# A four-layer graph network on one core: batch normalisation applied on DVE, ReLUs ahead of the square roots, GpSimd's work reordered, and edge tiles spread among the transposes

## The edit

- Layer 2's normalisation: the application `y = r*scale - shift` moves from ACT to DVE, right behind the scale and shift; ACT does the ReLU of block m+1 before the square root of block m.
- POOL: chunk 1 of `dst_hot` goes to DVE; the low parts of `wr` and `wl` and of the mean matrix come ahead of the scaling of chunks 1 and 2; of `w3` POOL makes two of four low parts, after the third layer norm's split, and DVE the other two. Behind the second layer norm POOL has nothing until then.
- PE: edge tiles are placed one at a time between the transposes of layer 2's output (3 before, 3 between, 11 behind; 5 before and 11 behind in the kernel before), one tile fewer ahead of the second norm's transposes; the last projection runs pass by pass over the three output pieces instead of piece by piece, with the pass on `w3`'s low part last.
- Layer 1: the score vectors are written in all three slots by one set of matmuls with 48 columns (`SC = 3 * SV`), where sets of 4 columns were written before; the row of reciprocal degrees is made after the transposes; `cnt_mean` on DVE moves behind `xT_low`; two of ACT's splits of `wl` move ahead.

```diff
     HALF = H // 2
     SW = 10 * H
     SV = 2 * H
+    SC = 3 * SV
     ZB = 4
     PIECES = [(0, 0, D, 6), (1, 0, D // 2, 7), (1, D // 2, D, 0)]
     CGB = 0
...
             nc.gpsimd.tensor_scalar(mask[:], cnt_T[:], 0.0, NO_EDGE, ALU.is_equal, ALU.mult).then_inc(S["mask_ok"], 1)
             pool.wait_ge(S["mask_ok"], 1)
-            def low_weights(raw, part, high_ok, low_ok, steps=1, first=0):
-                for k in range(first, KT):
+            def low_weights(raw, part, high_ok, low_ok, steps=1, first=0, last=KT):
+                for k in range(first, last):
                     pool.wait_ge(S[high_ok], min(k + 1, steps))
                     nc.gpsimd.tensor_tensor(part[1][:, k], raw[:, k], part[0][:, k].bitcast(F32), ALU.subtract).then_inc(S[low_ok], 1)
                     pool.wait_ge(S[low_ok], k + 1)
...
             scaled = [0]
             pool.wait_ge(S["ln1_h_dve"], 1)
             pool.wait_ge(S["counts_pe"], NT)
-            pool.wait_ge(S["dstw_ok"], 1)
-            scaled_part(dst_hot, dst_hot, ew_scale, "dstw_ok", 1)
+            low_weights(wr_s, wr_part, "wr_hi", "wr_lo", KT, last=2)
+            low_weights(wl_s, wl_part, "wl_hi", "wl_lo", KT, last=3)
+            low_weights(wr_s, wr_part, "wr_hi", "wr_lo", KT, first=2)
+            low_weights(wl_s, wl_part, "wl_hi", "wl_lo", KT, first=3)
+            pool.wait_ge(S["mat_hi"], 1)
+            nc.gpsimd.tensor_tensor(mat_part[1][:], cnt_mean[:], mat_part[0][:].bitcast(F32), ALU.subtract).then_inc(S["mat_lo"], 1)
+            pool.wait_ge(S["mat_lo"], 1)
             pool.wait_ge(S["srclo_ok"], 1)
             scaled_part(src_lo, src_hot, ew_lo, "srclo_ok", 1)
             pool.wait_ge(S["srchi_ok"], 1)
             scaled_part(src_hot, src_hot, ew_hi, "srchi_ok", 1)
+            pool.wait_ge(S["dstw_ok"], 2)
             scaled_part(dst_hot, dst_hot, ew_scale, "dstw_ok", 2)
             scaled_part(src_lo, src_hot, ew_lo, "srclo_ok", 2)
             scaled_part(src_hot, src_hot, ew_hi, "srchi_ok", 2)
-            low_weights(wr_s, wr_part, "wr_hi", "wr_lo", KT)
-            pool.wait_ge(S["mat_hi"], 1)
-            nc.gpsimd.tensor_tensor(mat_part[1][:], cnt_mean[:], mat_part[0][:].bitcast(F32), ALU.subtract).then_inc(S["mat_lo"], 1)
-            pool.wait_ge(S["mat_lo"], 1)
-            pool.wait_ge(S["h_lo"], NT)
-            low_weights(wl_s, wl_part, "wl_hi", "wl_lo", KT)
-            low_weights(w3_s, w_part, "w3_hi", "w3_lo", KT)
+            pool.wait_ge(S["h_lo"], 2 * NT)
+            for k in range(2):
+                pool.wait_ge(S["w3_hi"], KT)
+                nc.gpsimd.tensor_tensor(w_part[1][:, k], w3_s[:, k], w_part[0][:, k].bitcast(F32), ALU.subtract).then_inc(S["w3_lo"], 1)
+                pool.wait_ge(S["w3_lo"], k + 1)
         @block.scalar
...
             first_deviation(1)
             layernorm_act(1)
+            split_wl(1, 3)
             for j in range(2):
                 act.wait_ge(S["h1T_pe"], j + 1)
                 nc.scalar.activation(xT_part[0][:, 2 * j:2 * j + 2, :], halves(4 + j), ACT.Relu).then_inc(S["h1T_hi"], 1)
...
             act.wait_ge(S["tuT_pe"], 1)
             nc.scalar.copy(tuT[:], bank[3][0:SW, 0:N]).then_inc(S["tuT_ok"], 1)
             split_wr(2, 4)
+            split_wl(3, 4)
             act.wait_ge(S["cntmean_ok"], 1)
             nc.scalar.copy(mat_part[0][:], cnt_mean[:]).then_inc(S["mat_hi"], 1)
...
                     leaky_scores(h + 1)
                 exponentials(h)
             nc.scalar.activation(warm[:], eps_s[:], ACT.Sqrt).then_inc(S["warm_ok"], 1)
-            split_wl(1, KT)
             first_deviation(2, 2)
             layernorm_act(2)
...
                 nc.scalar.copy(w_part[0][:, k], w3_s[:, k]).then_inc(S["w3_hi"], 1)
             act.wait_ge(S["srclo_ok"], 3)
             low_tiles(9, 13)
-            def normed_features(m):
-                act.wait_ge(S["bnsh_ok"], m + 1)
-                nc.scalar.activation(y_s[:, m, :], r_s[:, m, :], ACT.Identity, bias=bn_sh[:, m:m + 1], scale=bn_sc[:, m:m + 1]
-                                     ).then_inc(S["y_ok"], 1)
-            for m in range(KT):
+            def rectified_features(m):
                 act.wait_ge(S["l2_pe"], m + 1)
                 nc.scalar.activation(r_s[:, m, :], bank[4 + m][:, 0:N], ACT.Relu,
                                      bias=cols_s[:, CGB + m:CGB + m + 1]).then_inc(S["relu_ok"], 1)
+            def feature_deviation(m):
                 act.wait_ge(S["bn_ok"], m + 1)
                 nc.scalar.activation(bn_sd[:, m:m + 1], bn2[:, m, 1:2], ACT.Sqrt, bias=eps_s[:, 0:1]).then_inc(S["bnsd_ok"], 1)
-                if m:
-                    normed_features(m - 1)
-            normed_features(KT - 1)
+            rectified_features(0)
+            for m in range(KT):
+                if m + 1 < KT:
+                    rectified_features(m + 1)
+                feature_deviation(m)
             first_deviation(3)
             layernorm_act(3)
...
             layernorm_dve(1, relu=False)
-            dve.wait_ge(S["rdegb_pe"], 1)
-            dve.wait_ge(S["cnt_act"], NT)
-            nc.vector.tensor_tensor(cnt_mean[:], cnt[:], bank[1][:, 0:N].unsqueeze(1).broadcast_to([P, NT, N]), ALU.mult
-                                    ).then_inc(S["cntmean_ok"], 1)
+            target_part(1)
             dve.wait_ge(S["v_pe"], 1)
             dve.wait_ge(S["v_zero"], 1)
-            v_ps = bank[3][:, 0:KT * SV].rearrange("p (k c) -> p k c", k=KT)
-            nc.vector.tensor_copy(v_slot[:, 0:KT, 0:4:2, :], v_ps.unsqueeze(2).broadcast_to([P, KT, 2, SV])).then_inc(S["v_hi"], 1)
+            v_ps = bank[3][:, 0:KT * SC].rearrange("p (k s c) -> p k s c", k=KT, c=SV)
+            vb_ps = bank[3][0:1, KT * SC:KT * SC + SV]
+            nc.vector.tensor_copy(v_slot[:, 0:KT, 0:4:2, :], v_ps[:, :, 0:2, :]).then_inc(S["v_hi"], 1)
             dve.wait_ge(S["ld_rows"], 16)
-            nc.vector.tensor_tensor(vb_s[:], bank[3][0:1, KT * SV:(KT + 1) * SV], ab_b[0:1], ALU.add).then_inc(S["vb_ok"], 1)
+            nc.vector.tensor_tensor(vb_s[:], vb_ps, ab_b[0:1], ALU.add).then_inc(S["vb_ok"], 1)
             dve.wait_ge(S["v_hi"], 1)
-            nc.vector.tensor_tensor(v_slot[:, 0:KT, 4, :], v_ps, v_slot[:, 0:KT, 0, :].bitcast(F32), ALU.subtract).then_inc(S["v_lo"], 1)
+            nc.vector.tensor_tensor(v_slot[:, 0:KT, 4, :], v_ps[:, :, 2, :], v_slot[:, 0:KT, 0, :].bitcast(F32), ALU.subtract
+                                    ).then_inc(S["v_lo"], 1)
             dve.wait_ge(S["vb_ok"], 1)
             nc.vector.tensor_copy(v_slot[0:1, KT, 0:4:2, :], vb_s[:].unsqueeze(1).broadcast_to([1, 2, SV])).then_inc(S["v_hi"], 1)
             dve.wait_ge(S["v_hi"], 2)
...
                 dve.wait_ge(S["h1T_hi"], j + 1)
                 nc.vector.scalar_tensor_tensor(out=xT_part[1][:, 2 * j:2 * j + 2, :], in0=halves(4 + j), scalar=0.0,
                                                in1=xT_part[0][:, 2 * j:2 * j + 2, :].bitcast(F32), op0=ALU.max, op1=ALU.subtract).then_inc(S["h1T_lo"], 1)
+            dve.wait_ge(S["rdegb_pe"], 1)
+            dve.wait_ge(S["cnt_act"], NT)
+            nc.vector.tensor_tensor(cnt_mean[:], cnt[:], bank[1][:, 0:N].unsqueeze(1).broadcast_to([P, NT, N]), ALU.mult
+                                    ).then_inc(S["cntmean_ok"], 1)
             dve.wait_ge(S["tuT_ok"], 1)
             nc.vector.tensor_tensor(tuT[32:64], bank[3][32:64, 0:N], tuT[32:64].bitcast(F32), ALU.subtract).then_inc(S["tuT_lo"], 1)
...
                 one = slice(m, m + 1)
                 then(nc.vector.reciprocal(bn_rs[:, one], bn_sd[:, one]))
                 then(nc.vector.tensor_tensor(bn_sc[:, one], bn_rs[:, one], cols_s[:, CGB + KT + m:CGB + KT + m + 1], ALU.mult))
-                nc.vector.scalar_tensor_tensor(out=bn_sh[:, one], in0=bn2[:, m, 0:1], scalar=bn_sc[:, one],
-                                               in1=cols_s[:, BTC + m:BTC + m + 1], op0=ALU.mult, op1=ALU.subtract, reverse1=True
-                                               ).then_inc(S["bnsh_ok"], 1)
+                then(nc.vector.scalar_tensor_tensor(out=bn_sh[:, one], in0=bn2[:, m, 0:1], scalar=bn_sc[:, one],
+                                                    in1=cols_s[:, BTC + m:BTC + m + 1], op0=ALU.mult, op1=ALU.subtract))
+                nc.vector.tensor_scalar(y_s[:, m, :], r_s[:, m, :], bn_sc[:, one], bn_sh[:, one], ALU.mult, ALU.subtract
+                                        ).then_inc(S["y_ok"], 1)
             for m in range(KT):
                 dve.wait_ge(S["relu_ok"], m + 1)
...
             dve.wait_ge(S["mat_hi"], 2)
             nc.vector.scalar_tensor_tensor(out=mat_part[1][:], in0=halves(2), scalar=2.0 ** -LIFT, in1=mat_part[0][:].bitcast(F32),
                                            op0=ALU.mult, op1=ALU.subtract).then_inc(S["mat_lo"], 1)
+            for n in (2, 3):
```

(57 more changed lines are left out.)

## The computation

```python
h = max(layernorm(x), 0); x = x + L0(h)   # x@W+b, 3 diffusion steps with the symmetric adjacency, relu
h = max(layernorm(x), 0); x = x + L1(h)   # graph attention, 8 heads: scores, softmax over the sources of a target, sum
h = max(layernorm(x), 0); x = x + L2(h)   # below
h = max(layernorm(x), 0); x = x + L3(h)   # below

# L2: mean over neighbours, two projections, batch normalisation over the nodes
mean_nb = segment_sum(x[src], dst) / max(deg, 1)
h = relu(mean_nb @ W_l.T + b_l + x @ W_r.T)
mu = mean(h, axis=0); var = mean((h - mu) ** 2, axis=0)
out = (h - mu) * rsqrt(var + eps) * gamma + beta
# L3: weighted sum over edges, then a projection
msgs = x[col] * edge_weight[:, None]
agg = segment_sum(msgs, row)            # row = src, col = dst
out = agg @ weight.T
```

## The kernel as it stood

| | |
|---|---|
| median of 3 runs | 109.03 us (108.86 to 109.56) |
| profiled execution: its own time / its span | 107.73 us / 105.9 us |
| busy: PE, DVE, ACT, POOL | 95.0, 77.5, 63.3, 50.3 us |
| POOL scales edge chunks 1 and 2 | 32.87 to 49.6 us of the span |
| POOL `wr_low` (x4), then `mat_low` | from 49.68 for 5.34 us, from 55.09 for 1.27 us |
| POOL `wl_low` (x4), then `w_low` for layer 3 (x4) | from 64.91 for 7.15 us, from 72.14 for 7.99 us |
| second layer norm, h ready for the transposes | at 63.2 us |
| PE: projections of layer 2 | 67.83 to 79.1 us |
| batch normalisation, first statistics to last application | 78.91 to 86.90 us |
| last aggregation / last projection | from 94.60 for 3.13 us / from 97.73 for 5.66 us |

### Its profile

The page is one execution under the profiler, slowest core; times in us unless marked ns, Lnnn a source line. Parts: engine busy times, 40 slices in busy tenths (PEclk is TensorE's granted clock), DMA queues, the critical chain, the costliest instruction groups (busy, mean ns, idle before and its releaser), DMA issues.

```text
span 105.9 us, 1838 instructions
## 1 busy us (share of the span) xinstructions
PE 95.0 (90%) x657; PEld 75.2 (71%) x657; DVE 77.5 (73%) x190; ACT 63.3 (60%) x142; POOL 50.3 (47%) x48
## 2 busy tenths in 40 slices
PE   5999998999999999799899999999998339979990
PEld 2476772753499666688799879999996126859890
DVE  3899989899766739999967789944994459922241
ACT  3869628679273797999994187894106556523100
POOL 6008998007005999999992004999992000000000
PEclk9999999999999999999999999999999985999999
DMA  2999999950000000000000000000000000000013
GB/s 56 312 311 415 350 385 391 381 216 4 3 0 0 0 6 0 0 0 0 0 0 6 0 0 0 0 9 0 0 3 0 0 0 0 6 0 0 0 66 132
DMA packets 5001, 8.08 MB, mean 76 GB/s; under 512 B 1152, under 2 KB 1408, under 8 KB 4992
## 3 DMA queue, kind: packets, MB, share of 16 engines
q1 hardware_dynamic: 4704, 7.44, 20.0%
q10 hardware_dynamic: 288, 0.52, 1.6%
HBM read 7.44 MB, written 0.52 MB: 75 GB/s over the span
## 4 chain that ended last, share of the span: by engine, by line
PE 40%; DVE 28%; ACT 15%; POOL 7%; issue 3%; DMA 2%; DVEq 0%; ACTq 0%; POOLq 0%
PE banks L876 12%; POOL ew_hi L274 7%; PE banks L1124 5%; ACT src_lo L378 5%; DVE prod L711 4%; PE banks L955 4%; PE banks L1060 4%; DVE src_hot L575 4%; PE banks L911 3%; PE banks L990 3%; DVE dst_hot L569 2%; DVE src_hot L569 2%; ACT l_normed L505 2%; DMA edges_i<-in_edges 2%; DVE src_lo L575 2%
## 5 line engine op out<-in xcount | busy, mean ns | idle before, releaser
L876 PE MATMUL banks<-src_hot,dst_hot 128*128 128x256 f16 x68 | 17.1, 289 | 0.0
L876 PE MATMUL banks<-src_lo,dst_hot 128*128 128x256 f16 x68 | 17.0, 287 | 0.0
L307 POOL TENSOR_TENSOR wl_low<-w_l2l,wl_high 128x512 fp32r<-128x512 f32 x4 | 6.9, 1730 | 8.8 <-issue 8.5
L274 POOL CAST ew_hi<-ew_man 128x34 f16<-128x34 f32 x1 | 7.2, 7152 | 5.9 <-DVE ew_exp L607 5.9
L378 ACT ACTIVATE src_lo<-src_hot,ew_lo 128x256 f16<-128x256 f16 x16 | 7.3, 575 | 2.6 <-POOL ew_scale L280 2.6
L859 PEld LDWEIGHTS banks<-dst_hot,src_hot 128*128 128x128 f16 x68 | 6.6, 98 | 3.1 <-DVE src_hot L569 1.3
L859 PE MATMUL banks<-dst_hot,src_hot 128*128 128x256 bf16 x68 | 8.7, 278 | 0.1
L313 POOL TENSOR_TENSOR dst_hot<-dst_hot,ew_scale 128x512 bf16<-128x512 bf16 x5 | 5.2, 1046 | 7.3 <-DVE h L549 7.0
L876 PEld LDWEIGHTS banks<-src_hot,dst_hot 128*128 128x128 bf16 x68 | 7.2, 106 | 1.4
L897 PE MATMUL banks<-w_l,prod 128*128 128x512 f32 x16 | 8.0, 591 | 0.0
L876 PEld LDWEIGHTS banks<-src_lo,dst_hot 128*128 128x128 bf16 x68 | 6.9, 102 | 1.4
(11 more groups left out here) (205 smaller groups left out, 263.7 us busy)
## 6 DMA issues: line engine op xcount, KB each, us to landing
w_l<-in_w SPq DMA_DIRECT2D x1, 1024.0 KB, 7.2
w_l<-in_ws SPq DMA_DIRECT2D x1, 1024.0 KB, 9.5
probs<-in_ws_T SPq DMA_DIRECT2D x1, 1024.0 KB, 11.2
w_l2l<-in_wl_T SPq DMA_DIRECT2D x1, 1024.0 KB, 12.0
w_l<-in_w_T SPq DMA_DIRECT2D x1, 1024.0 KB, 13.9
w_l<-in_wr_T SPq DMA_DIRECT2D x1, 1024.0 KB, 7.1
rows_s<-in_rows SPq DMA_DIRECT2D x1, 522.0 KB, 10.5
x<-in_x ACTq DMA_DIRECT2D x2, 256.0 KB, 3.0
```

The costliest lines, as they stand in the source:

```text
L274: nc.gpsimd.tensor_copy(ew_hi[:], ew_man[:]).then_inc(S["pool_own"], 1)
L307: nc.gpsimd.tensor_tensor(part[1][:, k], raw[:, k], part[0][:, k].bitcast(F32), ALU.subtract).then_inc(S[low_ok], 1)
L876: last = nc.tensor.matmul(halves(2)[:, half, :], dst_hot[:, e // 2, half * P:(half + 1) * P, e % 2], part[:, e // 2, :, e % 2], start=(e + ...
```

## A guess before measuring

DVE and ACT, not PE, were taken to bound the kernel where the change acts most. Normalisation 4.5, clock 1.2 and layer 1 0.2, less 0.5 for the last projection, gave 5.4 us: 109.03 becomes 103.6 us, range 102.2 to 105.9.

## Timing with the edit

Run time went down by 3.9%.

| | before | changed |
|---|---|---|
| median | 108.94 us (107.83 to 109.56, 4 runs) | 104.42 us (104.12 to 104.57, 4 runs) |
| ratio, 95% interval | | 0.9614 (0.9538 to 0.9691) |
| profiled execution: time / span | 107.73 / 105.9 us | 104.12 / 102.3 us |
| mean granted clock of TensorE in it | 0.984 | 1.0 |
| transposes behind the second norm start | 63.24 us | 64.48 us |

The changed kernel is 4.5 us faster by the medians and 3.6 us by the two profiled executions. The kernel before is the one that varies: its profiled execution was faster than all four behind its median, so the medians lie further apart than the traces. Ratios and intervals leave out executions that took over 1.5% longer than the fastest of the same kernel, at a lower clock.

What follows compares the result with a forecast made beforehand.

Steps and rivals of the forecast that it cites:

- the largest term: Layer 2's normalisation: blocks on DVE alone take 1.55 us, four from 76.3 end near 82.4 against 86.9, 4.5 us earlier.
- The clock, predicted at 1.2 us: Behind layer 2's transposes: 44 matmuls take 5.0 us instead of 6.28, as PE stays busy; 1.2 us gained.
- That six tiles in the wait keep PE busy: Layer 2's normalisation: six edge tiles fill PE's wait, so PE stays busy; part of the 1.2 us term.
- DVE's scalings with POOL empty: Last three scalings of edge chunks: without POOL they take about 3.6 us, ending near 76.3 instead of 78.99.
- The blocks themselves: Layer 2's normalisation on DVE: statistics 0.65, scale and shift 0.6, application about 0.3, together 1.55 us a block.
- the projections would bind the last block: Layer 2: with scalings ending near 76.3, projections bind the normalisation's last block, its ReLU ready near 79 us.
- Layer 1, predicted 0.2 us earlier: Layer 1: 0.44 us of row matmuls leave the path, wider score vectors and DVE's extra chunk give part back; perhaps 0.2 gained.
- The prediction's case against itself: Before the second norm: POOL, at contended 2.0 us, finishes late; PE waits, clock falls, 6 us given back, 109.6; slower 0.03.
- The last projection, predicted to lose 0.5 us: Last projection by passes: a wait for the second high part and bunched outputs lose about 0.5 us.
- POOL's absence from the scalings: DVE's three scalings from 72.86 on: POOL beside them makes the last take 2.20 us, against 1.21 with POOL idle.

## Looking back

### Why the prediction was right, and where its steps missed

**The time.** The prediction said 103.6 us, 102.2 to 105.9, and 104.42 us were measured, against 108.94 before. The mechanism of the largest term was right, but that the number came so close is in part luck. The sum took 5.4 us, read from one trace, off the median of 109.03 us. The traces gave 3.6 us: the last application ended 3.0 us earlier where 4.7 were forecast (4.5 and 0.2 of layer 1), the clock and the transposes gave 1.5 where 1.2 were, and the last stage lost 0.9 where 0.5 were. Together the misses cost 1.8 us. What made up for most of them is that the traced execution of the kernel before took 107.73 us, 1.3 less than the median the sum started from.

**The main cause is the shorter chain of the normalisation, with the clock that it saves.** Scale and shift are applied on DVE instead of ACT, and ACT does the ReLUs ahead of the square roots. These two moves alone, on the kernel before, took it to 104.36 us, as much as the whole change gives (104.42). In the profile a block went from 2.1 us on DVE and ACT to 1.5 us on DVE, and the last application ended at 85.02 instead of 86.90 us. TensorE then waits less: in the kernel before it was busy 1.37 of the 5 us from 82 on, and its granted clock fell to 0.50, its level of 1.2 GHz, from 87 to 90 us; with the normalisation moved the clock stayed at 1.00 (2.4 GHz) in three executions of four and the 44 matmuls that follow took 5.00 instead of 6.28 us. With both moves taken back in the changed kernel it took 106.25 us, 1.8 more, with the clock still full. So the chain is worth about 1.8 to 1.9 us and the clock 1.3 us or more; but the clock can be saved once only, and the rest of the change saves it too: without the two moves it still ran 2.7% faster than the kernel before.

**Which of the two moves shortened the block stays open.** In the kernel before, DVE was busy 1.12 us and ACT 1.34 us of each block of 2.17 us, so the length came from the order and the handing over. A ReLU waited behind the application of an earlier block (0.60 us), and DVE's statistics waited for that ReLU. ReLUs ahead of the roots with the application left on ACT would take this wait out too. That kernel was not run.

**The clock, predicted at 1.2 us:** right for the trace, 1.28 us. It is a low figure, since the profiled execution was one of those that lost least. On other executions of the kernel before the mean granted clock was 0.984 at 107.6 to 108.05 us, 0.968 at 107.46 us, 0.952 to 0.953 at 108.56 to 109.62 us, and 0.937 to 0.938 at 110.86 to 111.12 us. Where in the span it fell in these is not shown, as they have no trace. The Trainium skill, "TensorE: Matmul & The Clock Gate", section "What's actually happening", says that the gate has only two levels, half and full rate; the rows here show 0.50 and 1.00 in whole stretches, and means between where it changed inside one.

**That six tiles in the wait keep PE busy:** PE was busy throughout, but the spreading alone does not do it. On the kernel before it gave ratio 1.0017 (0.9961 to 1.0074) and the clock fell as before; with the shorter chain and five tiles ahead of the transposes, none between, the profiled clock stayed at 1.0, though TensorE idled 2.2 us of 5 and the clock was 0.967 in one execution of four. Whether the spreading is what closed these gaps was not tried.

**DVE's scalings with POOL empty, predicted to end near 76.3 us:** the mechanism was right. They took 1.23 us each instead of 1.65, 2.31 and 2.20. With POOL put beside them again the last two took 2.32 and 2.21 us and a later operation on one column 1.17 instead of 0.22, and the kernel took 2.9 us more. But they ended at 77.7, mostly since the second norm came 1.24 us later, and so the blocks ended at 83.91 and not at 82.4. The blocks themselves took 1.5 us each as forecast (1.55): the application was sized at 0.3 us and took 0.41, the rest took less. That the projections would bind the last block was wrong, as the prediction's own numbers already had it (a ReLU ready near 79 us, a block that needs it some 2 us later). The last ReLU was ready at 81.16 us, and DVE, busy with the blocks before, took it up only at 81.37 us.

**Layer 1, predicted 0.2 us earlier:** this step failed, and in sign. The scores did start 0.33 us earlier (0.11 of them stood there ahead of layer 1), but the transposes behind the second norm started at 64.48 instead of 63.24 us. POOL's four low parts of `wl`, moved ahead, keep it busy until 59.1 instead of 56.4 us, and operations of DVE that read two tensors from SBUF wait for it: one residual add took 1.25 us instead of 0.41, and an operation on four columns up to 1.11 us, where it took up to 0.85 before and 0.16 at its shortest. Those that read PSUM kept 0.68 us. With the `wl` parts put back behind the norm, that add took 0.41 us, the transposes started at 63.09 us, and the kernel took 102.72. Counted from the norm ahead of layer 1 that is 0.28 us earlier than in the kernel before, so the gain forecast was there, and the new place of the `wl` parts took 1.6 us. The prediction's case against itself, POOL at 2.0 us a part and not done before the second norm, did not come about: the eight parts took 11.2 us, 1.4 each, and POOL ended 5.4 us ahead of the transposes. It cost through DVE. The Trainium skill, "SBUF — State Buffer", section "SBUF: two separate sides", says that DVE and GpSimd share a pair of ports that goes as a whole to whichever instruction starts first, and that a DVE operation with two SBUF inputs is blocked by a GpSimd operation that reads SBUF. By that, the trace agrees: the short operations grew by up to one POOL instruction (1.08 to 1.34 us).

**The last projection, predicted to lose 0.5 us:** 0.9 us were lost behind `mat_high`. PE waited 0.2 us for the second high part, and the three outputs finished in a bunch. With the order by pieces restored the kernel took 103.87 us: the order is 0.55 us by the medians and 0.4 by the traces. Behind it stay 0.5 us, of which 0.2 are a wait for the low parts of `w3`: they are now made there, two of them on DVE in 2.48 us together beside POOL, where the same form took 0.69 us each early in the kernel. The rest stays open.

**So on top of the normalisation the rest of the change gave nothing.** Against the kernel with the two moves of the normalisation alone, the last application ends 1.11 us earlier (scalings faster, second norm later) and the last stage is 0.89 us longer, and the medians are 104.36 and 104.42 us. The prediction had given POOL's absence from the scalings 2.7 us, half of the gain.

### What to carry to other kernels

Look at the chain of small operations that hands over between two engines while TensorE runs dry: shortening it may pay twice, in the chain and in TensorE's clock behind it. Look first at what stands between two links in an engine's stream, here an application ahead of a ReLU. Filling such a wait with the same work in another order did not help here. A gain read from one trace belongs to the time of that trace: do not take it off a median that lies elsewhere. When work is moved off an engine's busy stretch, price what it does in the stretch that takes it: here the place beside the attention took back at least 1.2 of the 2.5 us won beside the scalings.

### What the runs showed of the hardware

A POOL operation of 1.1 to 1.3 us lengthened DVE operations of several sizes that read two tensors from SBUF and started behind it: one column, 0.22 to 1.17 us; 256 columns, 0.41 to 1.25 us. One that started 0.07 us ahead of it kept 0.16 us. The tiny operations lose the most by ratio. The granted clock of the kernel before, whose trace has TensorE idle 3.6 of 5 us, differed from execution to execution (0.984 to 0.952, 107.5 to 109.6 us). It was 0.998 to 1.0 in the four executions of the changed kernel with the old normalisation (idle 1.5 us of the same five), and 1.0 in all four with POOL put back beside the scalings (idle 2.0 us). With the normalisation alone moved, TensorE was busy 1.30 of the 3.5 us from 82 on and the clock was 1.0 in the trace but 0.967 in another execution, so the shorter wait of the whole change is also the safer one: 0.999 to 1.0 in its four executions.
